# Layer 2's attention in a four-layer kernel: the order of five kinds of work on three engines

**Trace summary.** One profiled execution on the slowest core, in us unless ns is written; L12 is line 12 of the kernel. 1 busy time (PEld: TensorE's weight loads), 2 busy tenths in 40 slices (PEclk: granted clock), 3 DMA queues, 4 the chain that ended last, 5 costly groups with the idle time before them and its releaser, 6 DMA issues. The chain is left out here.

```text
span 625.4 us, 12361 instructions
## 1 busy us (share of the span) xinstructions
PE 586.9 (94%) x4056; PEld 370.7 (59%) x4059; DVE 392.6 (63%) x872; ACT 361.9 (58%) x842; POOL 238.8 (38%) x226
## 2 busy tenths in 40 slices
PE   9999989899999999899989999988989998899996
PEld 4554348887797667567656444444756766634442
DVE  2777745744466468568764796738856856455564
ACT  5457846365754545784795554454587489364532
POOL 2000750472570038676464231311356237333122
PEclk9999999999999999999999999989999999999999
DMA  7940424665675011000001301300000000220320
GB/s 245 340 186 1 134 69 139 209 214 169 195 213 167 29 30 30 6 2 18 18 2 29 109 2 47 108 0 19 2 2 1 2 1 2 59 79 1 83 73 17
DMA packets 36926, 47.66 MB, mean 76 GB/s; under 512 B 5088, under 2 KB 23264, under 8 KB 36352
## 3 DMA queue, kind: packets, MB, share of 16 engines
q1 hardware_dynamic: 33888, 39.66, 20.5%
q0 software_dynamic: 2976, 7.21, 3.7%
HBM read 37.55 MB, written 9.31 MB: 75 GB/s over the span
## 5 line engine op out<-in xcount | busy, mean ns | idle before, releaser
L1265 ACT ACTIVATE arena<-bank 128x512 f32<-128x512 f32 (+7 forms) x222 | 123.8, 561 | 88.5 <-PE bank L575 48.7
L575 PE MATMUL bank<-arena,w 128*64 128x128 f32 (+3 forms) x552 | 143.6, 415 | 4.0 <-ACT arena L1265 2.2
L1265 ACT ACTIVATE arena<-bank,arena 128x128 f32<-128x128 f32 (+1 forms) x244 | 87.6, 386 | 90.4 <-PE bank L575 28.0
L575 PE MATMUL bank<-arena 128*64 128x128 f32 (+7 forms) x840 | 96.4, 329 | 6.6 <-ACT arena L1265 5.7
L575 PE MATMUL bank<-xn_b,w 128*128 128x512 f32 (+1 forms) x196 | 94.7, 611 | 5.5 <-DVE arena L2483 4.2
L575 PEld LDWEIGHTS bank<-arena,w 128*64 128x64 f32 (+1 forms) x552 | 63.3, 162 | 38.1 <-issue 23.8
L575 PE MATMUL bank<-arena,work 128*128 128x128 f32 x624 | 81.7, 278 | 2.5 <-POOL arena L2655 1.3
L575 PEld LDWEIGHTS bank<-arena,work 128*128 128x128 f32 x624 | 75.7, 192 | 12.7 <-issue 11.9
L575 PEld LDWEIGHTS bank<-arena 128*64 128x64 f32 (+4 forms) x840 | 57.8, 159 | 41.2 <-ACT arena L1265 23.4
L575 PEld LDWEIGHTS bank<-xn_b,w 128*128 128x128 f32 (+1 forms) x196 | 33.7, 188 | 45.9 <-issue 22.6
L2581 POOL DMA_INDIRECT slots_in<-arena x32 | 32.6, 1019 | 66.3 <-DVE arena L2139 56.5
(11 more groups left out here) (223 smaller groups left out, 843.8 us busy)
## 6 DMA issues: line engine op xcount, KB each, us to landing
work<-in_ew SPq DMA_DIRECT2D x46, 256.0 KB
w<-kept SPq DMA_DIRECT2D x32, 128.0 KB, 3.2
work<-kept SPq DMA_DIRECT2D x32, 128.0 KB, 3.2
slots_in<-work SPq DMA_DIRECT2D x2, 1472.0 KB, 18.3
arena<-in_eb SPq DMA_DIRECT2D x46, 64.0 KB
arena<-slots_in SPq DMA_DIRECT2D x10, 256.0 KB, 4.0
slots_out<-arena POOLq DMA_DIRECT2D x10, 256.0 KB, 3.8
w_ew<-in_ew SPq DMA_DIRECT2D x1, 2048.0 KB, 12.2
```

The lines of the kernel that those rows point to most:

```text
L575: return nc.tensor.matmul(o, lhsT, rhs, start=start, stop=stop, skip_group_check=True)
L1265: return nc.scalar.activation(o, i, f, bias=bias, scale=scale, **kw)
```

**Starting point.**

- runs: 626.57, 626.72, 630.27 us; median 626.72
- profiled execution: time, span: 627.23 us, 625.4 us
- TensorE busy: 586.9 us, 94%
- VectorE busy: 392.6 us, 63%
- ScalarE busy: 361.9 us, 58%
- GpSimd busy: 238.8 us, 38%
- granted TensorE clock, mean: 0.996

**Task.**

```python
# mixer: gated recurrences of keys and values, then attention over the last L = 32 steps of E = 4 states
A  = 1.0 - jnp.minimum(G.sum(axis=1), 1.0)
nK = _pscan(A, gK, iK).reshape(n, E, t_pad, DK)
nV = _pscan(A, gV, iV).reshape(n, E, t_pad, DV)
...
scores = jnp.einsum('nhtd,netld->nhtel', Q, uk) / jnp.float32(np.sqrt(DK))
probs = jax.nn.softmax(scores.reshape(n, H, t_pad, E * L), axis=-1).reshape(scores.shape)
Y = jnp.einsum('nhtel,netld->nthd', probs, uv).reshape(n, t_pad, H * DV)
s = (Y @ w_O)[:, :t]
# mixing
r = jax.nn.sigmoid(jnp.einsum('btc,dc->btd', xr, W_r))
k_act = jnp.square(jax.nn.relu(jnp.einsum('btc,dc->btd', xk, W_k)))
out = r * jnp.einsum('btc,dc->btd', k_act, W_v)
...
x = x + s * _silu(out)
```

**Change tried.** Nothing is computed in another way; instructions take other places in their engines' lists. TensorE: values m-4 go ahead of the turn m-2 of the same step, and mixing's last product (`v2`) one step later. ScalarE: mixing's three passes (`gated`) go behind the second exponentials; the tail is cut in two, the last copy of values behind the first exponentials and that of keys behind the third; the pass of `tz` and, in second halves, the first pass for layer 3 move by a step or within one. VectorE: maxima m go ahead of the reciprocal m-1; `scaled_norm` for layer 3 goes behind the first maxima; two side passes move by a step.

```diff
--- before.py
+++ after.py
@@ -68,7 +68,7 @@
 
 
 ROUTE3_STEPS = [{5: 1, 6: 1, 8: 2, 9: 2}, {}]
-ATT_SIDE = [{4: 1, 5: 1, 6: 2, 8: 2}, {3: 1, 4: 1, 6: 1, 7: 1, 8: 2}]
+ATT_SIDE = [{4: 1, 5: 1, 6: 2, 8: 2}, {4: 1, 6: 1, 7: 1, 8: 2}]
 ROOM = 25952
 FIRST = ("F0", "F0", "F0", "S0.0", "F0", "F0", "S0.0", "F0", "F0", "F0", "M0.0", "M0.0", "F0", "M0.1", "M0.1", "F0",
          "M0.0", "M0.1", "S0.0", "S0.1", "M0.0", "S0.1", "M0.1", "S0.1", "M0.0", "M0.1", "M0.0", "M0.1")
@@ -1048,9 +1048,11 @@
                             now[0] = 3
                             shared3(0)
                             now[0] = 2
+                        if 4 <= m < MB + 2:
+                            value(m - 4)
                         if m < MB + 2:
                             turned(m - 2)
-                        if m == 2:
+                        if m == 3:
                             o = fresh("slow", "v2", g)
                             if now[1] + g == 0:
                                 unread(o, 3)
@@ -1060,7 +1062,7 @@
                             ahead()
                         if m == MB + 2 and g == 1:
                             weights_turned(0)
-                        if 4 <= m:
+                        if MB + 2 <= m:
                             value(m - 4)
                         if m == MB + 1:
                             ahead()
@@ -1566,7 +1568,13 @@
                         fn(vt[:, lo:lo + n], psum("vt", g, c)[:, 0:n * DK].rearrange("p (a b) -> p a b", b=DK),
                            ACT.Copy).then_inc(*step("vt_s", g, c))
                         reached[("vt", g, c, "read")] = reached[("vt_s", g, c)]
+
+                    def keys_of(c):
+                        blocks = blocks_in(g, c)
+                        lo, n = blocks[0], len(blocks)
+                        act.wait_ge(*at("rec", g, c))
                         fn(rec[64:128, lo:lo + n], rec[0:64, lo:lo + n], ACT.Copy).then_inc(*step("keys", g, c))
+
                     def sums_out():
                         after(("gst", g))
                         fn(sum_t[:], psum("gst", g)[0:3 * C * NE].bitcast(BF16)[:, 0:P], ACT.Copy).then_inc(
@@ -1596,15 +1604,19 @@
                                 queries(0)
                         if c >= 2:
                             values_of(c - 2)
+                            keys_of(c - 2)
                         if g and c == 2:
                             square(3, 0)
                         if g and c == 3:
                             rsqrt(3, 0)
                     queries(1)
                     values_of(C - 2)
+                    keys_of(C - 2)
                     nc.scalar.preload_act_table_set(EXP_TANH)
                     yield "tail"
                     values_of(C - 1)
+                    yield
+                    keys_of(C - 1)
 
                 def layer2_att(g, tail, following):
                     def onward():
@@ -1659,7 +1671,9 @@
                         reached[("pv", g, n, "read")] = reached[("yt", g, n)]
                     ahead = entry3(0)
                     for m in range(MB + 4):
-                        if m == 4:
+                        if m == 3 and g == 1:
+                            next(ahead, None)
+                        if m == 5:
                             after(("of", g), *([("x", 3, 0)] if g else []))
                             fn(tz[:], of[:], ACT.Tanh, scale=0.25).then_inc(*step("tz", 2, g))
                         if m == 5 and g == 0:
@@ -1670,12 +1684,10 @@
                             turned(m - 2)
                         if m < MB:
                             probs(m)
-                        if m == 3 and g == 1:
-                            next(ahead, None)
-                        if m == 0:
+                        if m in (0, 2):
+                            next(tail, None)
+                        if m == 1:
                             gated()
-                            for _ in tail:
-                                pass
                         if m >= MB + 1:
                             onward()
                         if m == MB + 2 and g == 1:
@@ -2366,8 +2378,6 @@
                         if c:
                             next(side, None)
                     states_of(C - 1)
-                    if g == 1:
-                        scaled_norm(3, 0)
                     for _ in side:
                         pass
 
@@ -2400,13 +2410,16 @@
                     if g:
                         dve.wait_ge(ready["three"], 16 * 5)
                     for m in range(MB + 2):
+                        if m == 3 and g == 1:
+                            next(ahead, None)
                         if m < MB:
                             picked(m)
+                            maxima(m)
+                        if m == 0 and g == 1:
+                            scaled_norm(3, 0)
                         if 1 <= m < MB + 1:
                             sums(m - 1)
-                        if m < MB:
-                            maxima(m)
-                        if m in (3, MB, MB + 1):
+                        if m in (4, MB, MB + 1):
                             next(side, None)
                         for _ in range(ATT_SIDE[g].get(m, 0)):
                             next(ahead, None)
```

**Effect.**

| | before | changed |
|---|---|---|
| runs | 626.57, 626.72, 630.27, 636.53 us | 633.46, 634.57, 634.76, 637.10 us |
| median | 628.5 us | 634.66 us |
| span of the profiled execution | 625.4 us | 631.7 us |
| TensorE busy | 586.9 us | 587.2 us |
| granted TensorE clock, mean | 0.996 | 0.994 |

The account below looks back on a forecast made before the run. TensorE, busy 94% of the span, was taken to bound the kernel, with ScalarE setting the pace at attention starts. Four attentions at 1.5 us each took 6.0 us off 626.7, giving 620.8 us, range 617.0 to 625.8.

Parts of the forecast that it names:

- values ahead of turns cover short waits before turns: TensorE in the attentions: values placed before turns also fill short waits before turns; no separate size given.
- behind the fifth score TensorE is full: Later attention steps: 2.74 us from scores to scores with no idle time before either, so little more is won.
- one wait for a bank, that of the fifth score: Attention start before the change: the fifth score waits 0.53 us for a bank that exponentials hold.
- The mechanism at the start: Attention start: second exponentials right behind the values' copy, maxima ahead of the reciprocal; third exponentials and fifth score 1.3 us earlier.
- sum of 1.5 us for each attention: Layer 2's four attentions: estimated gain of 1.5 us each, 6.0 us off 626.7 us.
- The way to a slower time: Nothing won at starts; later turns, copies and exponentials show 0.15 us in each of 32 steps: 631.5 us.

**Why the prediction was wrong.**

**The outcome.** 620.8 us was forecast, with 617.0 to 625.8 us as the range and 6% for slower by over 1%. Measured were 634.66 us, 1.0113 times the kernel before.

**The main cause.** Four PSUM banks are shared in an attention by its turns (the transposes of a step's probabilities), its values (the products of probabilities and values), mixing's and the gates' products and the output product, and the ring gives them out in the order in which TensorE's program asks for them. Values ahead of turns and mixing's last product a step later change that order. In first halves the turn of the third step came onto the bank of the gates' product, read late by VectorE, and the output product onto that of the third pair of values; in all four attentions the turn of the fifth step came onto that of the first pair. ScalarE copies values late. In the two first halves TensorE waited 1.83, 1.31 and 1.50 us, and 1.95, 0.81 and 1.50 us, in such places, and in each second half 1.49 us. Behind the wait of 1.95 us it ran over 3 us at half clock. With all engines' lists left as the change makes them and only banks chosen whose readers are done, the kernel took 622.1 us instead of 634.66 us, and the longest wait of the fifth step's turn was 0.59 us. In its profiled execution the four attentions took 4.55, 1.11, 5.72 and 1.10 us less than the changed kernel's, 12.5 us in all, and the waits that went sum to 4.64 + 0.9 + 4.26 + 0.9 = 10.7 us. The rest is nearly all in the third attention, where TensorE did some 3.3 us of its work at half clock, which by an estimate from that length costs some 1.6 us. With only the bank of the gates' product freed in first halves the changed kernel took 629.59 us. With the kernel before left alone but for the changed kernel's banks it took 646.77 us, 1.0302 times the time of the kernel before. So the bank order alone is enough to bring a loss, and with the banks chosen the changed kernel's loss is gone.

**The step that failed.** The prediction said that values ahead of turns cover short waits before turns, and that behind the fifth score TensorE is full, so that little more changes there. It put new waits of turns and output products for a bank at nothing, without a reason: it named one wait for a bank, that of the fifth score, and never asked which bank of the ring each of the other products gets in the new order. Those waits came to 4.64 and 4.26 us in the two first halves and 1.49 us in each second half. TensorE, busy 25.51 of 26 us in that stretch of the third attention, was then busy 23.09 of 26 us. The ring stands in the text of the kernel, and the gates' pass at VectorE's fifth step too; the seventeen requests of a first half's attention up to its output product, written in two lines, show three of them on banks with late readers.

**What was right.** The mechanism at the start: the prediction had the second exponentials start ahead of mixing's passes and the fifth score come 1.3 us earlier; it came 1.08 us earlier. Its sum of 1.5 us for each attention, 6.0 us in all, fits the kernel with free banks: its attentions took 1.29, 1.44, 1.53 and 1.43 us less than before, and the layer norm's pass, moved behind the first maxima, saved another 0.4 us ahead of each second half, a term that the prediction did not have. The medians are 622.1 us against 628.15 us, and the ratio is 0.988 (0.9839 to 0.9921). (The two profiled executions differ by only 4.3 us, as this one reached the first attention 2.3 us later than the kernel before; the changed kernel, whose lists are the same, reached it 0.3 us later.) No run gave such banks to the kernel before; its turns wait at most 0.42 us, so little of this gain can come from the banks alone.

**The way to a slower time** that the prediction named, 631.5 us, was another one: turns and their copies on ScalarE come later in each step and delay the exponentials. In the kernel with free banks a turn in the full stretch starts 2.09 us behind its step's scores, where it started 1.16 us behind them, and that kernel is the faster one. What made the time longer was the banks that the new order of requests brought.

**Banks and waits.** In this program a product's first matmul waits by semaphore until the last reader of its bank is done. The runs show the price of such a wait where the reader stands late in its engine's list: up to 1.95 us in the changed kernel, and 2.75 us in the kernel before with the changed kernel's banks. The Trainium skill, PSUM — Partial Sum Buffer, in its section on PSUM bank collisions, asks that PSUM be guarded by semaphores by bank and quadrant, not by address. No run here shows a collision.

**What to carry to other kernels.**

Where products draw their PSUM banks from a ring, moving one of them in TensorE's list can change the bank of each one behind it: write down each request's bank, its last owner and the place of that owner's reader in its engine's list, for the old and the new order before a gain is counted. If a trace says that a matmul waits for an engine that does not make its input, look for the reader of its output's bank. Where the order of the work is right and the ring's is not, choose the bank by whose reader is done first; here this turned 1.1% lost into 1.2% won against the kernel before, with no further instruction moved.

**What the runs showed of the hardware.**

One wait can cost more than its length. In the changed kernel TensorE stood still for 1.95 us at 466.6 and its granted clock was 1.00 in that pause and 0.97 to 470, and then 0.58 over the next 4 us, that is, for most of them at 1.2 instead of 2.4 GHz; groups of four matmuls that took 0.39 us took 0.64 us, while TensorE itself was busy all the time. The pause of 1.83 us in the first attention had no such effect (1.00 from 267 to 274 us). In the kernel before with only its banks changed, a pause of 2.75 us was followed by a clock of 0.50 over 5 us.

The length of the pause alone does not decide it. In that same kernel turn 4 waits 2.03 us in both second halves, up to 337.19 and up to 546.84:

```profile
336.00:342.00 6.00, 4.80 (x32) 3.60 (x32) 1.58 (x4) 3.21 (x14) 2.84 (x3) 0.72 0.00 0
547.00:552.00 5.00, 5.00 (x50) 3.56 (x50) 2.29 (x6) 3.28 (x13) 3.12 (x4) 1.00 0.00 0
```

Behind the one the clock falls, behind the other it stays whole. The Trainium skill, TensorE: Matmul & The Clock Gate, Part 1, has two states of the gate, at half and at full clock, and says that they are set by how busy the engine has been recently. The rows agree on the two levels (0.50 and 1.00 in stretches that hold one of them alone), and the falls quoted here all come in a pause or behind one; why one of two like pauses brings a fall is open.
